# An attention and mixture-of-experts layer: ranks summed by TensorE, two TensorE waits a tile, two head buffers

## The chip, the cores and the metric

The kernel runs on one NeuronCore of one Trainium2 chip. The metric is the device time of one launch in microseconds (us). TensorE does matrix products, VectorE elementwise work and reductions, ScalarE functions, GpSimd further elementwise work and the indirect DMAs, SyncE issues most other DMAs. Each engine runs its own instructions in the order written and meets the others by semaphores.

## The reference

The inputs are x (16 sequences of 128 tokens, 256 channels, fp32), a context of the same shape, gate weights of eight heads, a router (256 to 8) and eight experts (256 to 1024 to 256).

```python
x = x + _L0_xattn_ref(_layernorm(x), ctx, ctx, ...)   # per head: C = (q kT / sqrt(32)) * D, D from gates,
                                                      # h = C / max(|sum C|, exp(-max_log_D)) v, then RMS norm
# _L0_ffn_ref, on t = _layernorm(x) as 2048 tokens:
logits = t @ switch_w + switch_b
route_prob = jax.nn.softmax(logits, axis=-1)
route_prob_max = jnp.max(route_prob, axis=-1)
routes = jnp.argmax(route_prob, axis=-1)
for e in range(n_experts):
    y = jax.nn.gelu(t @ w1[e] + b1[e]) @ w2[e] + b2[e]
    out = jnp.where((routes == e)[:, None], y, out)
x = x + out * route_prob_max[:, None]
```

## The kernel before

Everything is written out by hand for each engine; no scheduler moves anything. There are four stages.

Gates: the eight pairs of sequences are normed and turned, and the gates computed.

Attention: a loop over eight pairs, `attention(i)` on every engine. TensorE makes scores and head values; VectorE forms products, `divide()` (lines 1194 to 1211, the heads scaled into `heads`), `sum_squares()` (line 1215) and `stats_x1` (lines 1226 and 1230); ScalarE squares the heads and turns sums into scales (`square_heads`, `rms`, `rstd`); GpSimd's `residual` (lines 567 and 574) multiplies `heads` by the scale and adds it to the rows, except for the last pair, where VectorE does it (lines 1305 and 1311). TensorE then turns the new rows (`turn_x1`, line 947), ScalarE copies them (`x1_cols`, line 738), TensorE makes their logits (`route`, line 935), VectorE takes them (`late_logits`, line 1238). After the loop the last three pairs pass through these steps in an order of their own. `heads` is one buffer, so `divide()` of a pair waits until `residual` of the pair before has read it (`x1_ready`). Between its steps TensorE runs filler products, `idle(n, bank)`, of 128 by 512 (line 818), whose results nobody reads.

Routing: tokens are sorted by expert into 23 tiles of 128 slots (`TILES`; `TP` is 24), each tile with one expert. With token `p` of group `b` (16 groups of 128, `B`), VectorE makes the one-hot of the chosen expert, TensorE (lines 986 and 987) counts within each group the tokens before a token and the group's totals, and VectorE turns both into a position by a scan over groups and experts (lines 1350 to 1366). `at_place` (128 by 2048, line 1378, in two halves) marks the slot in a tile, `in_tile` (line 1372) the tile, `spread` (128 by 1536, GpSimd, line 620) is `in_tile` times the token number and the probability in three parts. Sixteen products (line 993) sum them to one table (`chosen`), from which VectorE makes `gather_u` (line 1390, `route_ready`). GpSimd then gathers token rows from DRAM, four tiles ahead.

Feed-forward: in step `s`, TensorE interleaves, for eight chunks `c`, six products of tile `s` with the first weights (`up`, line 1019) and two of tile `s - 2` with the second (`down`, line 1038); half way come four transposes of tile `s + 1` (`turn_tokens`, line 1006). Expert weights are addressed through registers, which are loaded from `tile_expert` four at a time (line 1047). ScalarE applies gelu (line 802); VectorE in each step runs `finish(s - 3)` (lines 1445 to 1453), `split_hidden(s - 1)` second half (lines 1430 and 1433), `tokens(s + 2)` (lines 1408 to 1416), `token_cols(s + 1)` (line 1423, `tokc_ready`) and `split_hidden(s)` first half. That order is fixed; in it, `tokc_ready` for tile `s` comes behind `finish(s - 4)` and `split_hidden(s - 2)`.

## Time and profile before

| | us |
|---|---|
| median of 3 runs | 315.82 (315.5 to 317.33) |
| profiled execution, its own time | 315.95 |
| span of its instructions | 314.2 |
| TensorE busy | 285.6 (91%) |
| VectorE busy | 247.7 (79%) |
| ScalarE busy | 180.3 (57%) |
| GpSimd busy | 135.3 (43%) |

The profile is of one execution, 0.13 us above the median; 1.75 us of its time lie outside the span. TensorE's busy time includes the filler products. Times within the trace count from the span's start. In rows, PE is TensorE's products, PEld its weight loads, DVE VectorE, ACT ScalarE, POOL GpSimd, SP SyncE; an engine's name with q (PEldq) is its sequencer.

### The profile page before, as it was taken

To read this page: it belongs to the slowest core of one execution; us is meant where nothing else is said; L and a number is where in the kernel's file an instruction comes from. 1 tells how busy PE (TensorE), PEld (TensorE's weight loads), DVE (VectorE), ACT (ScalarE), POOL (GpSimd) and SP (SyncE) were. 2 spreads that over 40 slices of the span, in tenths; PEclk is the share of its full clock that TensorE was granted. 3 is DMA by queue.
4 is the path that set the end of the run, shared out by engine and by line. 5 is a ranking of instruction groups with operands and counts; after the bars stand their busy time and mean duration, and the time that the engine had idled before them with its cause. 6 is when DMAs were issued, how large, how long until landed. Compare 5 with 4: busy or idle time off the path is not lost.

```text
span 314.2 us, 8118 instructions
## 1 busy us (share of the span) xinstructions
PE 285.6 (91%) x2407; PEld 202.6 (64%) x2419; DVE 247.7 (79%) x633; ACT 180.3 (57%) x353; POOL 135.3 (43%) x153
## 2 busy tenths in 40 slices
PE   6899897999999989788976999999999999999990
PEld 2898444566666756644435777777777777777750
DVE  4673555999999998866965888898898888988661
ACT  4565595999999998423001654455455455445420
POOL 7400035386585647330257135354354455332343
PEclk9999999999999999959997999999999999999996
DMA  6899488379552571104405303222213123112100
GB/s 153 288 331 351 157 315 281 94 258 311 175 199 64 189 235 51 36 34 138 165 14 155 99 22 53 50 36 42 52 27 55 35 36 51 25 22 25 19 10 0
DMA packets 30708, 36.56 MB, mean 116 GB/s; under 512 B 6016, under 2 KB 26688, under 8 KB 30544
## 3 DMA queue, kind: packets, MB, share of 16 engines
q1 hardware_dynamic: 23824, 29.82, 28.5%
q0 software_dynamic: 4416, 5.15, 10.1%
q10 hardware_dynamic: 2432, 1.11, 1.2%
q8 instruction: 23, 0.38, 0.5%
q14 instruction: 13, 0.11, 0.1%
HBM read 28.50 MB, written 8.47 MB: 118 GB/s over the span
## 4 chain that ended last, share of the span: by engine, by line
PE 64%; DVE 12%; DMA 6%; POOL 4%; issue 4%; ACT 4%; POOLq 1%; DVEq 0%; SPq 0%; ACTq 0%
PE psum L1019 20%; PE psum L1038 19%; PE psum L909 6%; PE psum L926 4%; PE psum L847 4%; POOL shared L586 3%; DMA shared<-decay_dram 3%; PE psum L818 2%; PE psum L935 2%; PE psum L901 2%; DMA weights<-in_L_ffn_w_dram 2%; DVE shared L1378 2%; PE psum L1006 2%; PE psum L899 1%; DMA out_dram<-shared,scatter_now 1%
## 5 line engine op out<-in xcount | busy, mean ns | idle before, releaser
L802 ACT ACTIVATE shared<-psum,b_cols,gelu_scale 128x128 f32<-128x128 f32 x184 | 69.3, 457 | 84.3 <-PE psum L1019 84.3
L1019 PEld LDWEIGHTS psum<-shared,weights 128*128 x1104 | 78.5, 99 | 25.9 <-issue 3.4
L1019 PE MATMUL psum<-shared,weights 128*128 128x128 f16 x1104 | 93.4, 222 | 1.9 <-DVE shared L1423 1.9
L1038 PE MATMUL psum<-weights,shared 128*128 x368 | 87.6, 327 | 0.9 <-issue 0.2
L640 POOL DMA_INDIRECT out_dram<-shared,scatter_now x23 | 41.6, 1810 | 63.2 <-DVE shared L1453 62.6
L586 POOL COPY shared<-weights 32x256 f32<-32x256 f32 x48 | 27.9, 582 | 44.6 <-PE psum L909 40.8
L1248 DVE SCALAR_TENSOR_TENSOR weights<-weights,weight_scale 128x2048 f16<-128x2048 f32 x16 | 38.0, 2377 | 2.4 <-ACT weights L731 2.4
L1433 DVE SCALAR_TENSOR_TENSOR shared<-shared,hidden_scale 128x512 f16<-128x512 f32 x46 | 34.6, 751 | 1.6
L731 ACT ACTIVATE weights<-weights,weight_scale 128x2048 f16<-128x2048 f32 x16 | 32.0, 2000 | 4.0 <-DVE weight_scale L1262 4.0
L926 PE MATMUL psum<-shared 128*128 128x96 f32 x256 | 31.4, 276 | 0.4 <-DVE shared L1179 0.4
L699 ACT ACTIVATE shared<-weights 128x2048 f16<-128x2048 f32 x16 | 30.6, 1912 | 1.7 <-DMA weights<-in_L_ffn_w_dram 1.7
L926 PEld LDWEIGHTS psum<-shared 128*128 128x128 f32 x256 | 30.0, 192 | 1.9 <-issue 1.0
L1038 PEld LDWEIGHTS psum<-weights,shared 128*128 128x128 f16 x368 | 26.7, 98 | 7.0 <-issue 1.7
L818 PE MATMUL psum<-mask,identb 128*128 128x512 bf16 x122 | 30.3, 395 | 0.4 <-issue 0.2
L627 POOL DMA_INDIRECT shared<-x_dram,gather_now x19 | 20.0, 1054 | 17.4 <-DVE shared L1416 10.7
L1430 DVE TENSOR_SCALAR shared<-shared,hidden_scale 128x512 f16<-128x512 f32 x46 | 22.4, 486 | 5.7 <-ACT shared L802 4.8
L1179 DVE SCALAR_TENSOR_TENSOR shared<-psum,shared 128x512 f32<-128x512 f32 x32 | 20.6, 683 | 6.4 <-ACT shared L723 3.7
L909 PE MATMUL psum<-shared,weights 128*128 128x512 f32 x48 | 23.7, 616 | 0.3
L818 PEld LDWEIGHTS psum<-mask,identb 128*128 128x128 bf16 x127 | 12.8, 103 | 13.5 <-issue 1.6
L723 ACT ACTIVATE shared<-psum 128x512 f32<-128x512 f32 x32 | 17.4, 588 | 2.2 <-PE psum L901 2.1
L567 POOL TENSOR_TENSOR shared<-shared,head_rms 128x512 f32<-128x512 f32 x7 | 10.7, 1523 | 18.4 <-ACT head_rms L753 18.3
L1445 DVE SCALAR_TENSOR_TENSOR shared<-psum,y_scale,shared 128x256 f32<-128x256 f32 x23 | 11.1, 484 | 8.7 <-PE psum L1038 6.5
(192 smaller groups left out, 373.4 us busy)
## 6 DMA issues: line engine op xcount, KB each, us to landing
weights<-in_L_ffn_w_dram SPq DMA_DIRECT2D x16, 1024.0 KB, 7.7
x_dram<-rows SPq DMA_DIRECT2D x8, 258.0 KB, 2.7
rows<-in_x_dram SPq DMA_DIRECT2D x8, 256.0 KB, 5.9
shared<-in_ctx_dram SPq DMA_DIRECT2D x8, 256.0 KB, 5.3
shared<-in_ctx_dram SPq DMA_DIRECT2D x16, 128.0 KB, 2.2
out_dram<-rows SPq DMA_DIRECT2D x1, 2048.0 KB, 8.0
late_dram<-weights ACTq DMA_DIRECT2D x4, 256.0 KB, 6.2
shared<-late_dram SPq DMA_DIRECT2D x4, 256.0 KB, 8.2
```

What stands on the lines that cost most here:

```text
L586: nc.gpsimd.tensor_copy(q_diag[own, b % 2, :].rearrange("p (k c) -> p k c", k=KC)[:, :, P * g:P * (g + 1)], columns_at(b)[own, 0:D].rearra ...
L640: pool.indirect_dma_start(out=out_f, out_offset=bass.IndirectOffsetOnAxis(ap=scatter_now[:, u:u + 1], axis=0), in_=y_tile[:, u % 2, :], in ...
L699: nc.scalar.activation(junk, raw(e)[:, HALF * j:HALF * (j + 1)], ACT.Square, accum_out=partial_sums[:, j:j + 1]).then_inc(sq_done, 1)
L731: nc.scalar.activation(part(e, W1HI + HALF * h, HALF), raw(e)[:, HALF * h:HALF * (h + 1)], ACT.Copy, scale=scale_of(e, h)).then_inc(hi_rea ...
L802: ins = nc.scalar.activation(hidden[:, q, P * c:P * (c + 1)], hidden_ps[q][c // 4][:, P * (c % 4):P * (c % 4 + 1)], ACT.Gelu_apprx_tanh, b ...
L818: nc.tensor.matmul(psum[:, bank, :], stationary, moving, start=True, stop=True)
L909: nc.tensor.matmul(score_ps[k], columns_at(b)[:, D + P * k:D + P * (k + 1)], q_diag[:, b % 2, G * P * k:G * P * (k + 1)], start=True, stop ...
L926: last = nc.tensor.matmul(target, decay[:, q, P * h:P * (h + 1)], moving, start=True, stop=True)
L1019: last = nc.tensor.matmul(hidden_ps[q][c // 4][:, P * (c % 4):P * (c % 4 + 1)], part(e, w_at + F * k + P * c, P), tok_cols[:, q, P * (KC * ...
L1038: last = nc.tensor.matmul(out_, hid16[:, q, FC * P * j + P * c:FC * P * j + P * (c + 1)], w, start=(c == 0 and j == 0), stop=(c == FC - 1 ...
L1248: nc.vector.scalar_tensor_tensor(part(e, W1LO + HALF * h, HALF), raw(e)[:, HALF * h:HALF * (h + 1)], scale_of(e, h), part(e, W1HI + HALF * ...
L1433: nc.vector.scalar_tensor_tensor(hid16[:, q, FC * P + a:FC * P + b], hidden[:, q, a:b], hidden_scale[:, ds(e, 1)], hid16[:, q, a:b], ALU.m ...
```

## The change

Seven things are edited.

- `heads` becomes `heads_ring`, two buffers; `divide()` of pair `j` waits for `x1_ready` of pair `j - 2`; `sum_squares()` gets a wait for `heads_normed` of pair `j - 1`, because `head_rms` is still one buffer.
- After the attention loop VectorE and ScalarE do their steps in another order, and TensorE's filler counts are others.
- The one-hot is made in three instructions after the subtraction in place of five, in bf16 at once.
- TensorE sums the one-hot of all earlier groups into the ranks (15 more products) and the totals over groups (16 products of 8 columns), so VectorE reads finished ranks. The slot in a tile is then known from the rank alone, and the tile from the run's start. `at_place` is one comparison of 128 by 2048.
- `spread` is made on VectorE, not on GpSimd; the numbers that GpSimd writes beforehand are smaller and written earlier (on `scores_done`).
- TensorE loads all 24 expert registers once.
- In the feed-forward TensorE waits in a tile for `tok_ready` and `tokc_ready`; the waits for `tokc_ready` of an older tile, `gelu_ready`, `y_ready` and both `hid_ready` are gone from the tiles that have an `up`. The two last steps, with `down` alone, wait for `hid_ready[1]` and `y_ready` at their start.

```diff
-        heads = r([2, D])
+        heads_ring = [r([2, D]) for _ in range(2)]
...
-            for j, n, m in ((PAIRS - 3, 0, 0), (PAIRS - 2, 2, 16), (PAIRS - 1, 2, 0)):
+            for j, n, m in ((PAIRS - 3, 0, 8), (PAIRS - 2, 2, 4), (PAIRS - 1, 2, 0)):
                 idle(n, 0)
                 pe.wait_ge(logits_read, j + 3)
                 route(j).then_inc(logits_done, 1)
...
             pe.wait_ge(onehot_ready, 1)
-            nc.tensor.matmul(rank_ps, before[:], onehot_b, start=True, stop=True)
-            nc.tensor.matmul(total_ps, onesb[:], onehot_b, start=True, stop=True).then_inc(ranks_done, 1)
-            idle(42, 3)
+            nc.tensor.matmul(rank_ps, before[:], onehot.rearrange("p b e -> p (b e)"), start=True, stop=False)
+            for b in range(B - 1):
+                last = nc.tensor.matmul(rank_ps[:, E * (b + 1):], onesb[:],
+                                        onehot[:, b, :].unsqueeze(1).broadcast_to([P, B - 1 - b, E]),
+                                        start=False, stop=(b == B - 2))
+            last.then_inc(ranks_done, 1)
+            for b in range(B):
+                last = nc.tensor.matmul(total_ps, onesb[:], onehot[:, b, :], start=(b == 0), stop=(b == B - 1))
+            last.then_inc(totals_done, 1)
+            idle(34, 1)
             pe.wait_ge(spread_ready, 1)
...
-            idle(22, 3)
+            idle(20, 1)
...
             def turn_tokens(s, q):
                 pe.wait_ge(tok_ready, s + 1)
-                if s >= 2:
-                    pe.wait_ge(tokc_ready, s - 1)
...
             def up(s, q, e, c):
-                if c == 0:
-                    pe.wait_ge(tokc_ready, s + 1)
-                    if s >= 2:
-                        pe.wait_ge(gelu_ready[1], s - 1)
...
             def down(s, q, e, c):
-                if c == 0 and s >= 2:
-                    pe.wait_ge(y_ready, s - 1)
-                if c % 4 == 0:
-                    pe.wait_ge(hid_ready[c // 4], s + 1)
...
-            expert_regs = [pe.alloc_register(f"expert{u}") for u in range(8)]
+            expert_regs = [pe.alloc_register(f"expert{s}") for s in range(TP)]
+            pe.reg_load(expert_regs, tile_expert[0:1, 0:TP])
...
                 if s < TILES:
+                    pe.wait_ge(tokc_ready, s + 1)
                     e_up = expert(s)
+                else:
+                    pe.wait_ge(hid_ready[1], s - 1)
+                    pe.wait_ge(y_ready, s - 3)
...
             divide, sum_squares = after_heads(PAIRS - 1)
+            divide()
             late_logits(PAIRS - 3)
+            sum_squares()
             stats_x1(PAIRS - 2)
-            divide()
-            sum_squares()
-            late_logits(PAIRS - 2)
             residual(PAIRS - 1)
             stats_x1(PAIRS - 1)
+            late_logits(PAIRS - 2)
             scales()
             late_logits(PAIRS - 1)
...
-            link(vec4, nc.vector.tensor_scalar(key, diff, 0.0, float(E), ALU.is_lt, ALU.mult))
-            link(vec4, nc.vector.tensor_tensor(key, key, expert_no, ALU.add))
-            link(vec4, nc.vector.tensor_reduce(smallest, by_tile(key), AX_X, ALU.min))
-            link(vec4, nc.vector.tensor_tensor(by_tile(onehot), by_tile(expert_no), wide(smallest), ALU.is_equal))
-            nc.vector.tensor_copy(onehot_b, onehot).then_inc(onehot_ready, 1)
+            link(vec4, nc.vector.scalar_tensor_tensor(key, diff, 0.0, below, ALU.is_ge, ALU.mult))
+            link(vec4, nc.vector.tensor_reduce(smallest, key, AX_X, ALU.min))
+            nc.vector.tensor_tensor(onehot, below, wide(smallest), ALU.is_equal).then_inc(onehot_ready, 1)
...
+            link(vec4, nc.vector.tensor_tensor(key, rank_ps.rearrange("p (b e) -> p b e", e=E), onehot, ALU.mult))
+            link(vec4, nc.vector.tensor_reduce(rank, key, AX_X, ALU.add))
+            link(vec4, nc.vector.tensor_copy(run_i, rank))
+            link(vec4, nc.vector.tensor_scalar(run_i, run_i, P.bit_length() - 1, None, ALU.logical_shift_right))
+            link(vec4, nc.vector.tensor_copy(run_of, run_i))
+            link(vec4, nc.vector.scalar_tensor_tensor(place16, run_of, -float(P), rank, ALU.mult, ALU.add))
+            nc.vector.tensor_tensor(at_place, place_no.unsqueeze(1).broadcast_to([P, B, P]),
+                                    place16.unsqueeze(2).broadcast_to([P, B, P]), ALU.is_equal)
```

TensorE behind the attention loop: L947 turns the rows of a pair, L935 makes the logits, L818 is filler. Before:

```order
L935 MATMUL psum<-router_w,shared 128x96 [waits ncols_ready,logits_read]
L935 MATMUL psum<-router_w,shared 128x96 x3
L947 MATMUL psum<-ident,rows 128x128 [waits ncols_ready,x1_ready]
L947 MATMUL psum<-ident,rows 128x128 x3
L818 MATMUL psum<-mask,identb 128x512 x2
L935 MATMUL psum<-router_w,shared 128x96 [waits ncols_ready,logits_read]
L935 MATMUL psum<-router_w,shared 128x96 x3
L818 MATMUL psum<-mask,identb 128x512 x16
L947 MATMUL psum<-ident,rows 128x128 [waits ncols_ready,x1_ready]
L947 MATMUL psum<-ident,rows 128x128 x3
L818 MATMUL psum<-mask,identb 128x512 x2
```

The same place of the changed kernel (its L937, L925 and L808):

```order
L925 MATMUL psum<-router_w,shared 128x96 [waits ncols_ready,logits_read]
L925 MATMUL psum<-router_w,shared 128x96 x3
L808 MATMUL psum<-mask,identb 128x512 x8
L937 MATMUL psum<-ident,rows 128x128 [waits ncols_ready,x1_ready]
L937 MATMUL psum<-ident,rows 128x128 x3
L808 MATMUL psum<-mask,identb 128x512 x2
L925 MATMUL psum<-router_w,shared 128x96 [waits ncols_ready,logits_read]
L925 MATMUL psum<-router_w,shared 128x96 x3
L808 MATMUL psum<-mask,identb 128x512 x4
L937 MATMUL psum<-ident,rows 128x128 [waits ncols_ready,x1_ready]
L937 MATMUL psum<-ident,rows 128x128 x3
L808 MATMUL psum<-mask,identb 128x512 x2
```

The sixteen fillers ahead of the last turn are four, and eight stand ahead of the turn of pair 6.

VectorE at the same place, from the last product split of the loop (L1248) on; L1199 to L1207 are `divide()`, L1238 takes logits, L1226 and L1230 are `stats_x1`. Before:

```order
L1248 SCALAR_TENSOR_TENSOR weights<-weights,weight_scale 128x2048 [waits hi_ready]
L1238 SCALAR_TENSOR_TENSOR logits<-psum,rows,router_bias 128x8 [waits rstd_ready,logits_done]
L1238 SCALAR_TENSOR_TENSOR logits<-psum,rows,router_bias 128x8
L1226 BN_STATS stat<-rows 128x6 [waits x1_ready,moments_done]
L1226 BN_STATS stat<-rows 128x6
L1230 BN_AGGR rows<-stat 128x2 [waits stats_done]
L1230 BN_AGGR rows<-stat 128x2
L1199 SCALAR_TENSOR_TENSOR head_norm<-psum,exp_negmax 128x8 [waits heads_done]
L1199 SCALAR_TENSOR_TENSOR head_norm<-psum,exp_negmax 128x8
L1199 SCALAR_TENSOR_TENSOR head_norm<-psum,head_norm 128x8 [waits post]
L1199 SCALAR_TENSOR_TENSOR head_norm<-psum,head_norm 128x8
L1202 TENSOR_SCALAR head_norm<-head_norm 128x16 [waits post]
```

and in the changed kernel (L1235 is the split, L1183 to L1192 are `divide()`):

```order
L1235 SCALAR_TENSOR_TENSOR weights<-weights,weight_scale 128x2048 [waits hi_ready]
L1183 SCALAR_TENSOR_TENSOR head_norm<-psum,exp_negmax 128x8 [waits heads_done]
L1183 SCALAR_TENSOR_TENSOR head_norm<-psum,exp_negmax 128x8
L1183 SCALAR_TENSOR_TENSOR head_norm<-psum,head_norm 128x8 [waits post]
L1183 SCALAR_TENSOR_TENSOR head_norm<-psum,head_norm 128x8
L1186 TENSOR_SCALAR head_norm<-head_norm 128x16 [waits post]
L1187 RECIPROCAL head_norm<-head_norm 128x16 [waits post]
L1192 TENSOR_TENSOR shared<-psum,head_norm 128x256 [waits x1_ready,post]
L1192 TENSOR_TENSOR shared<-psum,head_norm 128x256
L1225 SCALAR_TENSOR_TENSOR logits<-psum,rows,router_bias 128x8 [waits rstd_ready,logits_done]
L1225 SCALAR_TENSOR_TENSOR logits<-psum,rows,router_bias 128x8
L1202 TENSOR_REDUCE head_rms<-shared 128x16 [waits heads_normed,heads_squared]
```

`divide()` of the last pair stands ahead of the statistics of pair 6, which wait for GpSimd.

TensorE from the last `down` product of one feed-forward tile into the next; an ISA row is a register instruction that makes an address. Before:

```order
L1038 MATMUL psum<-weights,shared 128x512
L1050 ISA
L1019 ISA [waits gelu_ready1,tokc_ready]
L1019 MATMUL psum<-shared,weights 128x128 x2
L1019 ISA
L1019 MATMUL psum<-shared,weights 128x128 x2
L1019 ISA
L1019 MATMUL psum<-shared,weights 128x128
L1019 ISA
L1019 MATMUL psum<-shared,weights 128x128
L1038 ISA [waits hid_ready0,y_ready]
```

and changed (L1008 is `up`, L1022 is `down`):

```order
L1022 MATMUL psum<-weights,shared 128x512
L1031 ISA [waits tokc_ready]
L1008 MATMUL psum<-shared,weights 128x128 x2
L1008 ISA
L1008 MATMUL psum<-shared,weights 128x128 x2
L1008 ISA
L1008 MATMUL psum<-shared,weights 128x128
L1008 ISA
L1008 MATMUL psum<-shared,weights 128x128
L1022 ISA
```

One register row and three of the four waits are gone.

## Rows read from the trace of the kernel before

**Rows 1.** The page, part 4: the chain that ended last, shares by engine

```profile
PE 64%; DVE 12%; DMA 6%; POOL 4%; issue 4%; ACT 4%; POOLq 1%; DVEq 0%; SPq 0%; ACTq 0%
```

**Rows 2.** The chain behind the attention loop: start us, us, what

```profile
130.82 2.44 POOL shared L567
...
133.43 1.19 POOL rows L574
...
141.42 2.11 PE psum L818 x9
...
145.88 0.37 DVE logits L1238 x2
```

**Rows 3.** Timeline of VectorE there: start us, us, engine, line, operation, count

```profile
130.00 2.34 DVE L1248 SCALAR_TENSOR_TENSOR weights<-weights,weight_scale 128x2048 f16<-128x2048 f32 x1
...
136.67 0.76 DVE L1207 TENSOR_TENSOR shared<-psum,head_norm 128x256 f32<-128x256 f32 x2
...
140.16 0.69 DVE L1311 TENSOR_TENSOR rows<-rows,shared 128x512 f32<-128x512 f32 x1
...
141.91 0.14 DVE L1284 TENSOR_SCALAR scale_tmp<-square_sums 128x8 f32<-128x8 f32 x1
...
143.81 0.17 DVE L1295 TENSOR_TENSOR y_scale<-scale_tmp 128x8 f32<-128x8 f32 x1
```

**Rows 4.** Windows: stretch, length, busy time by engine, granted clock (PEclk), DMA

```profile
136.00:140.00 4.00, 3.69 (x13) 2.26 (x12) 2.94 (x10) 1.92 (x6) 0.21 (x2) 0.50 0.19 66
...
168.00:172.00 4.00, 3.16 (x32) 3.17 (x33) 1.77 (x6) 0.25 (x1) 3.25 (x3) 0.57 0.56 150
```

**Rows 5.** DMA issues: out<-in, queue, operation, count, KB each, us to landing

```profile
out_dram<-rows SPq DMA_DIRECT2D x1, 2048.0 KB, 8.0
```

**Rows 6.** Timeline of the routing, 148 to 162 us

```profile
148.15 0.23 DVE L1336 CAST shared<-shared 128x128 bf16<-128x128 f32 x1
...
155.28 3.82 POOL L620 TENSOR_TENSOR shared<-shared 128x1536 f16<-128x1536 f16 x1 [19.07 <-DVE shared L1372]
...
160.24 0.51 PE L993 MATMUL psum<-shared 128*128 128x96 f16 x8 [0.57 <-DVE shared L1378]
...
161.38 0.18 DVE L1390 TENSOR_SCALAR gather_u<-shared 128x24 uint32<-128x24 f32 x1
```

**Rows 7.** The two halves of `at_place`: duration ns min/median/max, first and last start

```profile
L1378 DVE TENSOR_TENSOR shared<-shared x2: 1225/2506/3786, 155.3 to 156.4; 128x1024 f16<-128x1024 f16 x2
```

**Rows 8.** Groups of VectorE, 146 to 162 us: busy us, mean ns | idle before

```profile
L1372 DVE TENSOR_TENSOR shared<-shared 128x384 f16<-128x384 f16 x1 | 0.6, 557 | 0.0
...
L1365 DVE TENSOR_TENSOR shared<-shared 128x128 f32<-128x128 f32 x1 | 0.3, 293 | 0.0
...
L1359 DVE TENSOR_TENSOR shared<-shared 128x8 f32<-128x8 f32 x1 | 0.2, 166 | 0.0
```

**Rows 9.** The chain at the start of the feed-forward

```profile
168.84 3.25 PE psum L1019 x30
```

**Rows 10.** The chain through one feed-forward tile

```profile
231.32 0.50 PE psum L1038 x2
231.82 0.34 PE psum L1019 x6
232.16 0.33 PE psum L1038 x2
...
237.09 0.50 PE psum L1038 x2
```

**Rows 11.** The transposes of the tiles, by line, 178 to 300 us

```profile
L1006 PE MATMUL psum<-ident,shared x80: 216/219/219, 181.2 to 292.5; 128*128 128x128 f16 x80
```

**Rows 12.** Sequencer records of the feed-forward, by line

```profile
L1047 PEldq TENSOR_LOAD <-tile_expert x5: 327/331/350, 181.2 to 274.7; - x5
...
L1015 PEldq EVENT_SEMAPHORE  x21: 51/51/51, 177.4 to 294.5; - x21
```

**Rows 13.** Groups of VectorE, 180 to 290 us: the head of each tile

```profile
L1445 DVE SCALAR_TENSOR_TENSOR shared<-psum,y_scale,shared 128x256 f32<-128x256 f32 x19 | 9.2, 484 | 6.7 <-PE psum L1038 6.1 <-issue 0.4
```

More of the change, by code:

```diff
@@ L179, in xattn_ffn_kernel @@
         r.at += B * 4 * TP // 2
+        in_tile = r([B, TP], F16)
+        assert r.at <= 2 * KC * G * P
+        r = Region(2 * KC * G * P + 2 * (D + HD))
+        place_no, slot_no = r([P], F16), r([TP], F16)
+        tile_no = r([32, E])
+        values = r([B, 4], F16)
+        expert_below, tile_edge = r([E]), r([B])
+        top, total, prob, smallest, rank, run_of, tile_f = (r([B]) for _ in range(7))
+        place16, tile16 = r([B], F16), r([B], F16)
+        run_i = r([B], I32)
+        diff, chance, key = (r([B, E]) for _ in range(3))
+        onehot = r([B, E], BF16)
+        counts, run_tiles, run_end, run_start, zeros8 = (r([E]) for _ in range(5))
+        edges = r([E, B])
+        slot_cmp = r([32, E])
+        tile_expert_f = r([32])
         chosen = r([4 * TP])
         target_f = r([TP])
+        assert r.at <= stage1_at
         gather_u = sb("gather_u", [P, TP], U32)
@@ L778, in _ @@
                 attention(i)
+            square_heads(PAIRS - 1)
+            x1_cols(PAIRS - 2)
+            rms(PAIRS - 1)
             rstd(2 * PAIRS - 2)
[L782 to L784 removed]
             x1_cols(PAIRS - 1)
@@ L1203, in divide @@
                     chain(nc.vector.reciprocal(head_norm[:], head_norm[:]))
-                    if not (isinstance(j, int) and j == 0):
-                        dve.wait_ge(x1_ready, j)
+                    if j >= 2:
+                        dve.wait_ge(x1_ready, j - 1)
+                    heads = heads_ring[j % 2]
                     for q in range(2):
@@ L1375, in _ @@
-            link(vec4, nc.vector.scalar_tensor_tensor(place16, tile_f, -float(P), position, ALU.mult, ALU.add))
-            for h in range(2):
-                half = slice(B // 2 * h, B // 2 * (h + 1))
-                nc.vector.tensor_tensor(at_place[:, half, :], place_no.unsqueeze(1).broadcast_to([P, B // 2, P]),
-                                        place16[:, half].unsqueeze(2).broadcast_to([P, B // 2, P]),
-                                        ALU.is_equal).then_inc(at_place_ready, 1)
+            link(vec4, nc.vector.tensor_tensor(key, rank_ps.rearrange("p (b e) -> p b e", e=E), onehot, ALU.mult))
@@ new lines, in _ @@
+            dve.wait_ge(totals_done, 1)
+            nc.vector.memset(zeros8, 0.0)
+            link(vec4, nc.vector.tensor_copy(counts, total_ps))
+            link(vec4, nc.vector.tensor_tensor(edges, tile_edge.unsqueeze(1).broadcast_to([P, E, B]),
+                                               counts.unsqueeze(2).broadcast_to([P, E, B]), ALU.is_lt))
+            link(vec4, nc.vector.tensor_reduce(run_tiles, edges, AX_X, ALU.add))
+            link(vec4, nc.vector.tensor_tensor_scan(run_end, run_tiles, zeros8, 0.0, ALU.add, ALU.add))
@@ new lines, in _ @@
+            link(vec4, nc.vector.tensor_tensor(run_start, run_end, run_tiles, ALU.subtract))
+            link(vec4, nc.vector.tensor_tensor(key, onehot, run_start.unsqueeze(1).broadcast_to([P, B, E]), ALU.mult))
+            link(vec4, nc.vector.tensor_reduce(tile_f, key, AX_X, ALU.add))
+            link(vec4, nc.vector.tensor_tensor(tile16, tile_f, run_of, ALU.add))
+            link(vec4, nc.vector.tensor_tensor(in_tile, slot_no.unsqueeze(1).broadcast_to([P, B, TP]),
+                                               tile16.unsqueeze(2).broadcast_to([P, B, TP]), ALU.is_equal))
@@ L1382, in _ @@
+            nc.vector.tensor_tensor(spread, in_tile.unsqueeze(2).broadcast_to([P, B, 4, TP]),
+                                    values.unsqueeze(3).broadcast_to([P, B, 4, TP]),
+                                    ALU.mult).then_inc(spread_ready, 1)
             link(vec4, nc.vector.tensor_tensor(slot_cmp, run_end.unsqueeze(1).broadcast_to([P, 32, E]), tile_no,
```

102 lines of the change are left out of this document (22 added, 80 removed).

## The prediction

> **What bounds the kernel now.** I read the chain of waits first, then the timeline at the places it names, then clock and sequencer records. TensorE holds 64% of the chain and VectorE 12% [rows 1]; the reader is to see that these shares lie in different stages. The change touches three.
>
> Between attention and routing, the chain runs through GpSimd's two steps of pair 6 (130.82 and 133.43 us), then through TensorE's sixteen fillers (the last nine took 2.11 us), before the last logits are taken at 145.88 [rows 2]. The rows that the last turn needs were ready at 140.85 [rows 3], 2.5 us before the fillers ended at 143.53. At 145.88 VectorE had been free since 143.98 [rows 3].
>
> In the routing VectorE is the chain: the one-hot is ready at 148.38, the last half of the products with `at_place` starts at 160.24, and `gather_u` is ready at 161.56, so 13.2 us from one-hot to gather [rows 6].
>
> In the feed-forward TensorE is the chain, and it never stands idle, but it isn't at its own pace. Inside a tile six `up` products take 0.34 us and two `down` products 0.33, a chunk 0.66 to 0.67; the group at the tile's first chunk takes 0.50 [rows 10]. Eight chunks (5.29) and four transposes (4 x 0.056 = 0.22) make 5.51 us. The period is (292.5 - 181.2 - 0.17)/19 = 5.85 us [rows 11].
>
> **The change, step by step. Last pair.** VectorE's last `lo` ends at 132.34 [rows 3]. `divide()`, which stood behind the wait for GpSimd, now starts there. It takes 1.8 us by the row that ends at 137.43 [rows 3]; it now runs beside GpSimd's first step, which ends at 133.26 [rows 2], where it can be held up between 0 and 0.9 us, and I add 0.4. Heads are ready at 134.55, not 137.43. From there to the rows it took 3.4 us (137.43 to 140.85) [rows 3]: square, sum, ScalarE's two steps, `residual`. The same steps follow now, but the statistics of pair 6 (about 1 us) stand ahead of `residual`, half of them beside ScalarE: 3.9, so the rows are ready at 138.45, not 140.85. A filler has 512 columns, where 768 take 0.33 us [rows 10], so 0.22. TensorE's eight (1.8) end before the rows of pair 6 come at 134.62 [rows 2], and its two plus four end at about 138.0. From the fillers' end to the logits it took 2.35 us (143.53 to 145.88) [rows 2], some 1.3 of it turn and copy: 139.8. Here something new is late: the last logits product may overwrite only once VectorE has taken pair 6's, which now stands behind the last statistics, at 139.9. The product ends at 141.05, but VectorE is in `scales()`, ten small ops of 2.07 us together [rows 3], until 142.0. That work was hidden by the fillers and is now on the path. Last logits at 142.05 for 145.88: **-3.8 us**. The store of the rows takes 8.0 us [rows 5]; it starts by 141 and is done by 149, before the gather asks at 155.
>
> The second head buffer in the loop: `divide()` loses a wait, but the statistics behind it wait for the same step, and no row shows VectorE standing for it there. 0. The new wait in `sum_squares()` is met by then: 0.
>
> **One-hot.** Two of seven ops go, at 0.23 each [rows 6] and 0.03 of link: **-0.5 us**.
>
> **Ranks and totals.** 31 products ahead of `ranks_done` and `totals_done` for one. At the pitch of the rows nearest to them, eight of 96 columns in 0.51 us with the last one's own 0.2 [rows 6], 16 take about 0.9 and the totals 0.9 more. VectorE has 1.4 us of probability steps between, unchanged, so the ranks are hidden; without that cover they would cost 1.0.
>
> **VectorE from one-hot to `spread`.** Probabilities (one op of 128 columns, five small) 1.4. Then rank: one op of 128 columns from PSUM, one reduction, four small ones, at 0.38, 0.32 and 0.21 each with its link, from 0.29 and 0.17 bare [rows 8]: 1.5. `at_place`: the first half took 1.225 us, the second 3.786 [rows 7], and the second ended 1.1 us after GpSimd's `spread` (155.28 + 3.82 = 159.10) [rows 6]. I read this as one engine holding the other up; alone, each half is worth 1.14 more, so 2.3. Then four ops of 128 columns (1.3), four small ones (0.8) and `in_tile` at 0.56 [rows 8]: 2.7. `spread` on VectorE, 1536 elements at the rate of `in_tile`: 0.56 + 1152/0.96 ns = 1.8. The products 0.9, the last copy and `gather_u` 0.5. Sum 11.1 for 13.2: **-2.1 us**. The bounds of `at_place` and `spread` together are 4.0 (first half's rate) and 13.3 us (the second half's 3.7 ns an element); I take the first, since the second half ran beside GpSimd and nothing does now. The 34 fillers (7.5 us behind 1.8 us of products) end 0.4 before `spread`, at the full clock.
>
> From `gather_u` to the first `up` at 168.84 [rows 9] nothing is edited but the register load. Four registers take 0.33 us on TensorE [rows 12]; 24 in one instruction cost between that and six times as much, 2.0. TensorE's 22 fillers behind 160.75 ended at 165.6, and the first transposes, with the copy behind them, come some 1.8 ahead of `up`, at 167.0. With two fillers fewer there are 1.8 us of cover: 0, or 0.2 at the upper bound; I take 0.
>
> **Feed-forward.** Three of the four waits at a tile's head go, and one more at the transposes. They had been met already, so nobody was waited for; what they cost is the sequencer's time. Where two semaphores are waited for, one has a record of its own (0.05 us, 21 times) [rows 12], and around it the next comes 0.1 later. Three of these and one register row are 0.4 us a tile, and the sequencer is close ahead of the array, since the loss comes through as 0.17 at the first chunk [rows 10]. The five register loads of 0.33 [rows 12] go too, 0.27 each on the path. What is left is the array's own 5.51. Who is late next? VectorE: its tile begins with L1445, which stood 6.7 us in 19 tiles, 0.35 a tile [rows 13], so its own work is about 5.85 - 0.35 = 5.5 less a bit of waiting for gelu: 5.45. The two are within 0.1 of each other; `tokc_ready` is given two thirds through VectorE's tile, so small delays of VectorE are absorbed. I take 5.54. Over the 21 tiles with both halves: 21 x 0.31 = **-6.5 us**. Bounds: 5.50 (-7.3) and 5.70 (-3.1). The end is fixed: the last `finish` waited for a scatter's landing, not for TensorE, so the half-tile wait that the last steps now make is covered.
>
> Here a rule speaks against the change. The rows show six products of 128 columns in 0.34 us, 57 ns each [rows 10]. The Trainium skill, "TensorE: Matmul & The Clock Gate", section Back-to-back issue gap, gives a sustained 81 ns for a product of 128 columns in a stream with weight loads. By that, a tile's 52 such products alone would be 4.2 us for the 2.9 of the rows, the array would be the bound with its waits hidden, and this term would be near 0 (309.6). The measured 57 ns decides against it.
>
> Sum: 3.8 + 0.5 + 2.1 + 6.5 = 12.9. Against the profiled execution's own 315.95, which is 0.13 above the median: **303.1 us**.
>
> **The rivals.** (a) VectorE takes over the feed-forward at 5.65 a tile, TensorE standing for `tokc_ready`. For: the two are 0.1 apart. Against: VectorE stood before every tile. Gain there 4.2: 305.4.
>
> (b) The removed waits were hidden, and only the loads go (5 x 0.27 = 1.4): 308.2. Against: the 0.50 at each tile's head. It is also what the rule of the Trainium skill above comes to.
>
> (c) TensorE's clock. It was at half level (1.2 GHz) from 136 to 140 us [rows 4], after the engine had stood for pair 6's rows. Eight fillers now fill that gap. If it falls all the same, the eight fillers take 1.8 more and the turn 0.6, and ScalarE's copy of pair 6, which stands ahead of pair 7's scale, is late by that: +2.5, 305.6. And it was low at the first `up` (0.57 in 168 to 172) [rows 4], thirty products in 3.25 us, 108 ns each [rows 9]. If that goes, -1.4: 301.7.
>
> (d) Wide 16-bit ops are slow on VectorE by themselves, as the second half was: +9.3, 312.4.
>
> (e) **Slower than before.** The clock stays low after the first `up`, ahead of which TensorE stands, now with two fillers fewer. At half level a tile costs 5.5 us more; it decides from 12.9/5.5 = 2.3 tiles, and five tiles give 330.6. For: the low clock there [rows 4]. Against: later products ran at 57 ns again [rows 10], with TensorE as busy as it will be.
>
> (f) The feed-forward and the routing don't move, the time stays within 1%: 314.
>
> **How the numbers follow.** Forecast (301.8 to 304.6) 0.51; (a) 0.14; (b) 0.11; (c) low clock 0.08, and its absence at the first `up` 0.07; (d) 0.03; (e) 0.03; (f) 0.03. The range 300.5 to 307.5 holds the forecast, (a) and both of (c), 0.80; its low end takes 5.50 a tile and the clock's gain. A measurement of this kernel tells about 1% from no change. Faster by over 1%: 0.94; within 1%: 0.03; slower: 0.03.
>
> **What the profile after would show.** Last logits taken near 142; one-hot to `gather_u` 11.1; GpSimd idle there, `at_place` near 2.2 and `spread` near 1.7 us; transposes 5.54 apart, no register load in the tiles, VectorE's idle before `finish` near 0.05. I am wrong if the head of a tile still shows 0.50, if TensorE stands for `tokc_ready`, or if the granted clock is low elsewhere.

## The result and the profile after

The changed kernel took 302.58 us (median of 4 runs, 301.62 to 308.1) where the kernel before took 316.14 in the same session: a ratio of 0.957, 95% interval 0.952 to 0.961. Forecast were 303.1, and 300.5 to 307.5 as the range. Ratios and intervals, here and below, leave out executions that took over 1.5% longer than the fastest of the same kernel. The profiled execution of the changed kernel was the 308.1 one; its span is 306.4 us, and what made it long lies in the attention phase, which the change hardly touches, so it is left aside here and taken up below.

The comparison therefore runs from one fixed point, the end of VectorE's last `lo`. First VectorE's timeline of the changed kernel behind it (start us, us, engine, line, operation):

```profile
135.63 2.34 DVE L1235 SCALAR_TENSOR_TENSOR weights<-weights,weight_scale 128x2048 f16<-128x2048 f32 x1
...
139.23 0.76 DVE L1192 TENSOR_TENSOR shared<-psum,head_norm 128x256 f32<-128x256 f32 x2
...
142.92 0.69 DVE L1299 TENSOR_TENSOR rows<-rows,shared 128x512 f32<-128x512 f32 x1
...
144.67 0.33 DVE L1225 SCALAR_TENSOR_TENSOR logits<-psum,rows,router_bias 128x8 f32<-128x8 f32 x2
144.91 0.16 DVE L1271 TENSOR_SCALAR scale_tmp<-square_sums 128x8 f32<-128x8 f32 x1
...
146.84 0.17 DVE L1282 TENSOR_TENSOR y_scale<-scale_tmp 128x8 f32<-128x8 f32 x1
146.93 0.35 DVE L1225 SCALAR_TENSOR_TENSOR logits<-psum,rows,router_bias 128x8 f32<-128x8 f32 x2
```

They answer to [rows 3] and [rows 2]. The last `lo` ends at 137.97, heads are ready 2.0 us later, and the rows of the last pair 5.6 us later (142.92 + 0.69). The last logits begin to be taken at 146.93, 8.96 us later; before it was 13.54 (132.34 to 145.88). There is no idle mark in the last three rows: VectorE itself, with `scales`, is what the last logits wait for. Then the routing and the first `up`, from the chain of the same kernel (start us, us, what):

```profile
151.78 2.29 DVE shared L1340
...
156.71 1.76 DVE shared L1356
...
159.71 0.19 DVE gather_u L1368
...
160.82 3.09 DMA shared<-x_dram,gather_u
...
167.18 3.23 PE psum L1008 x30
```

`at_place` (L1340) takes 2.29 us in one piece, `spread` (L1356) 1.76 on VectorE; they stand for 4.93 us of `at_place` (155.26 to 160.19) and GpSimd's 3.82 beside it [rows 6, 7]. The feed-forward in two views: the transposes by line, with first and last start, and one tile of the chain.

```profile
L999 PE MATMUL psum<-ident,shared x80: 219/219/219, 179.8 to 284.6; 128*128 128x128 f16 x80
```

```profile
216.56 0.33 PE psum L1022 x2
216.89 0.34 PE psum L1008 x6
217.22 0.33 PE psum L1022 x2
217.55 0.33 PE psum L1008 x6
217.88 0.33 PE psum L1022 x2
218.21 0.33 PE psum L1008 x6
218.54 0.22 PE psum L999 x4
218.77 0.33 PE psum L1022 x2
```

Eighty transposes are twenty tiles: (284.6 - 179.8 - 0.17)/19 = 5.51 us a tile where [rows 11] gave 5.85, and no group of `down` in this stretch takes 0.50 any more [rows 10]. The one register load that is left:

```profile
L1028 PEldq TENSOR_LOAD <-tile_expert x1: 1799/1799/1799, 159.9 to 159.9; - x1
```

The last group shows who is late next in a tile, VectorE's groups from 178 to 285 us:

```profile
L1423 DVE SCALAR_TENSOR_TENSOR shared<-psum,y_scale,shared 128x256 f32<-128x256 f32 x19 | 9.2, 483 | 2.2 <-PE psum L1022 1.9
```

VectorE still stands before a tile's first step, 2.2 us in 19 tiles (6.7 before [rows 13]). So its own tile is about 5.4 us (5.51 - 2.2/19), and TensorE, at 5.50, is the bound.

### The profile page after: what moved, and what is told of

It reads as the page before. It is cut to its first block, busy times and chain, and to the rows that moved or that the text cites. A ratio compares the mean times of both kernels' runs of the same rounds, so it can differ in the third digit from the quotient of the medians.

```text
span 306.4 us, 8056 instructions
## 1 busy us (share of the span) xinstructions
PE 280.8 (92%) x2423; PEld 203.3 (66%) x2435; DVE 244.9 (80%) x626; ACT 180.1 (59%) x353; POOL 132.5 (43%) x152
## 4 chain that ended last, share of the span: by engine, by line
PE 69%; DVE 13%; POOL 5%; DMA 5%; issue 4%; ACT 1%; POOLq 1%; ACTq 0%; DVEq 0%; SPq 0%
PE psum L1008 20%; PE psum L1022 19%; PE psum L899 9%; POOL shared L588 5%; PE psum L837 5%; PE psum L916 4%; DMA shared<-decay_dram 3%; PE psum L808 2%; PE psum L891 2%; PE psum L925 2%; PE psum L999 2%; PE psum L889 1%; PE psum L824 1%; PE psum L827 1%; DMA shared<-late_dram 1%
## 5 line engine op out<-in xcount | busy, mean ns | idle before, releaser
L1008 PEld LDWEIGHTS psum<-shared,weights 128*128 x1104 | 77.8, 99 | 24.8 <-issue 2.5
L1008 PE MATMUL psum<-shared,weights 128*128 128x128 f16 x1104 | 92.3, 222 | 2.2 <-DVE shared L1401 2.2
L1022 PE MATMUL psum<-weights,shared 128*128 x368 | 87.5, 326 | 0.6 <-DVE shared L1411 0.6
L1235 DVE SCALAR_TENSOR_TENSOR weights<-weights,weight_scale 128x2048 f16<-128x2048 f32 x16 | 38.3, 2395 | 5.2 <-ACT weights L720 5.2
L1022 PEld LDWEIGHTS psum<-weights,shared 128*128 128x128 f16 x368 | 28.7, 98 | 3.0 <-issue 1.0
L808 PE MATMUL psum<-mask,identb 128*128 128x512 bf16 x108 | 25.3, 379 | 0.4 <-issue 0.2
L899 PE MATMUL psum<-shared,weights 128*128 128x512 f32 x48 | 25.2, 649 | 0.2
L808 PEld LDWEIGHTS psum<-mask,identb 128*128 128x128 bf16 x113 | 11.0, 100 | 10.6
L837 PE MATMUL psum<-shared,weights 128*128 128x96 f32 x128 | 17.2, 281 | 0.0
```

What stands on the lines that cost most here:

```text
L808: nc.tensor.matmul(psum[:, bank, :], stationary, moving, start=True, stop=True)
L837: last = nc.tensor.matmul(gates_ps[q][:, 0:GW], columns_of(t)[:, P * k:P * (k + 1)], gate_w[:, k, :], start=(k == 0), stop=(k == 2 * KC - 1))
L899: nc.tensor.matmul(score_ps[k], columns_at(b)[:, D + P * k:D + P * (k + 1)], q_diag[:, b % 2, G * P * k:G * P * (k + 1)], start=True, stop ...
L1008: last = nc.tensor.matmul(hidden_ps[q][c // 4][:, P * (c % 4):P * (c % 4 + 1)], part(e, w_at + F * k + P * c, P), tok_cols[:, q, P * (KC * ...
L1022: last = nc.tensor.matmul(out_, hid16[:, q, FC * P * j + P * c:FC * P * j + P * (c + 1)], w, start=(c == 0 and j == 0), stop=(c == FC - 1 ...
L1235: nc.vector.scalar_tensor_tensor(part(e, W1LO + HALF * h, HALF), raw(e)[:, HALF * h:HALF * (h + 1)], scale_of(e, h), part(e, W1HI + HALF * ...
```

## Experiments

Line numbers differ a little from kernel to kernel; the names are the same. So that the parts can be added, this table gives each profiled execution from one step to the next, in us: the end of the last `lo`; from there to the end of the step that takes the last logits (0.35 us behind its start, which was used above); to the first rank product on TensorE; to the end of `gather_u`; to the start of the transposes of the last tile; to the end of the span. "Dips" counts stretches of 3.4 us at half clock ahead of the last `lo`; one of 6.8 us counts as two.

| kernel | last `lo` | logits | rank | `gather_u` | last turn | end | `lo` to end | dips |
|---|---|---|---|---|---|---|---|---|
| before | 132.3 | 13.90 | 2.20 | 13.13 | 130.7 | 21.9 | 181.9 | 0 |
| e2 registers | 131.5 | 13.54 | 2.20 | 13.14 | 128.9 | 21.9 | 179.7 | 0 |
| e3 waits | 131.4 | 14.38 | 2.20 | 13.14 | 124.8 | 22.5 | 176.9 | 0 |
| e4 heads | 134.1 | 9.31 | 2.20 | 13.13 | 131.1 | 21.9 | 177.6 | 2 |
| e5 fillers | 133.7 | 11.91 | 2.20 | 13.11 | 131.3 | 21.9 | 180.4 | 1 |
| e6 routing | 132.8 | 13.50 | 1.68 | 10.92 | 131.4 | 21.9 | 179.4 | 1 |
| e7 spread | 133.3 | 13.96 | 2.20 | 12.40 | 131.3 | 21.9 | 181.8 | 1 |
| changed | 138.0 | 9.31 | 1.68 | 10.92 | 124.5 | 21.9 | 168.4 | 3 |
| changed, again | 135.9 | 9.31 | 1.67 | 10.91 | 124.7 | 22.2 | 168.8 | 3 |
| e1 one buffer | 134.9 | 10.43 | 1.68 | 10.91 | 124.6 | 21.9 | 169.5 | 2 |
| e8 last waits | 131.6 | 9.31 | 1.67 | 10.92 | 124.3 | 21.6 | 167.8 | 0 |
| e9 scales late | 133.6 | 8.63 | 1.67 | 10.91 | 124.7 | 22.5 | 168.4 | 1 |
| e10 more fillers | 131.5 | 9.30 | 1.67 | 10.91 | 124.0 | 21.9 | 167.8 | 0 |
| e11 together | 132.7 | 8.63 | 1.68 | 10.91 | 124.2 | 21.6 | 167.0 | 1 |

**Four parts, each alone on the kernel before.** Register loads (e2):

```diff
-            expert_regs = [pe.alloc_register(f"expert{u}") for u in range(8)]
+            expert_regs = [pe.alloc_register(f"expert{s}") for s in range(TP)]
+            pe.reg_load(expert_regs, tile_expert[0:1, 0:TP])
...
-                        if s % 4 == 2:
-                            load_experts(s + 2)
```

> The kernel before with one part of the change: TensorE loads all expert numbers once ahead of the feed-forward, its waits a tile stay. If TensorE's instruction stream is what holds a tile at 5.85 us (the prediction), each of the five loads that go gives back about 0.27 us: 1.0 to 1.6 us less, and the transposes of the tiles that had a load stand closer to 5.76 us. If the loads lay hidden in the array's own time: 0. If the one load of 24 registers (1.8 us in the changed kernel) isn't covered here, 0.5 to 1.8 us of this is lost again, and it shows before the first up step.

Measured: 0.996 of before (0.992 to 1.000). The row of the transposes:

```profile
L1006 PE MATMUL psum<-ident,shared x80: 216/219/219, 180.1 to 289.4; 128*128 128x128 f16 x80
```

(289.4 - 180.1 - 0.17)/19 = 5.74 a tile. Tile by tile, before had 5.70 to 5.79 and every fourth 6.06 to 6.14; here every tile has 5.69 to 5.78. So a load costs some 0.3 us in its tile, as much as its own record (0.33), and all of it comes through. The waits (e3), with the loads kept by fours:

```diff
-                if c == 0:
-                    pe.wait_ge(tokc_ready, s + 1)
-                    if s >= 2:
-                        pe.wait_ge(gelu_ready[1], s - 1)
...
-                if c == 0 and s >= 2:
-                    pe.wait_ge(y_ready, s - 1)
-                if c % 4 == 0:
-                    pe.wait_ge(hid_ready[c // 4], s + 1)
...
                 if s < TILES:
+                    pe.wait_ge(tokc_ready, s + 1)
                     e_up = expert(s)
+                else:
+                    pe.wait_ge(hid_ready[1], s - 1)
+                    pe.wait_ge(y_ready, s - 3)
```

> The kernel before with one part of the change: TensorE waits once a tile (twice for the two tiles after the last up steps) in place of six times, and the expert numbers are loaded by fours as before. By the prediction's sum the terms add: 21 x 0.31 less the loads' 1.4, so 5.1 us less. Theory now: the tile is the longer of the instruction stream (5.76 before, about 5.4 without the waits, plus 0.27 every fourth tile) and the array (5.50), so that the loads hide once the waits are gone: 6.0 to 6.5 us less. If the waits were hidden and only the loads cost: 0.

Measured: 0.980 (0.975 to 0.985), 6.3 us, an interval that holds 5.1 as well. The trace tells more:

```profile
L1004 PE MATMUL psum<-ident,shared x80: 219/219/219, 181.0 to 286.0; 128*128 128x128 f16 x80
```

(286.0 - 181.0 - 0.17)/19 = 5.52, the tile of the changed kernel, although the five loads are still in. This tells the two readings apart: a tile lasts as long as the longer of TensorE's instruction stream and its array. With the waits the stream is longer and each load is paid in full; without them the array is (5.50), and a load every fourth tile goes into the slack. The parts don't add: e2 gives 1.3 us by the medians and 1.8 by the traces (130.7 to 128.9), and nothing on top of e3.

Was anybody really waited for? These are the steps of VectorE in the kernel before ahead of the tile whose first `up` product starts at 242.30:

```profile
235.90 0.75 DVE L1433 SCALAR_TENSOR_TENSOR shared<-shared,hidden_scale 128x512 f16<-128x512 f32 x1
238.24 0.35 DVE L1453 TENSOR_SCALAR shared<-shared,probs 128x256 f32<-128x256 f32 x1
239.04 0.75 DVE L1433 SCALAR_TENSOR_TENSOR shared<-shared,hidden_scale 128x512 f16<-128x512 f32 x1
240.82 0.42 DVE L1423 COPY shared<-psum 128x512 f16<-128x512 f16 x1
```

The first line gives `hid_ready[0]` for this tile's `down`, the second `y_ready`, the third the `hid_ready[1]` that is asked for only in the middle, the fourth `tokc_ready`. Counted through the semaphores of tiles 4 to 22, the removed waits at a tile's head had been met for 3.6 us or more, and only the kept `tokc_ready` is close, at 0.9 us or more. So it is the cost of waits that are already met which goes.

The heads (e4), with single-buffer code replaced by `heads_ring`, the order behind the loop on VectorE and ScalarE, and `(PAIRS - 3, 0, 8), (PAIRS - 2, 2, 4)` as in the change, and the routing (e6), as in the change:

> The kernel before with one part of the change: the two buffers of normed heads with the new order behind the attention loop on VectorE and ScalarE, and fillers of 8 and 4 for 0 and 16; routing and feed-forward as before. The prediction has 3.8 us less, the two traces 4.6 (8.96 for 13.54 us from the last lo to the last logits). A rival: what is won in front of the routing is lost because the first expert's weights or the gather are late: under 1 us less.

> The kernel before with one part of the change: the routing (one-hot by one comparison, ranks from 15 more matmuls, spread on VectorE), and nothing else. The prediction: 0.5 at the one-hot and 2.1 from the one-hot to gather_u, 2.6 us less. The rival that VectorE's spread costs what GpSimd's did: 0 to 0.5 us less. The terms of the four kernels of this call, if they add, give the whole difference of 13.6 us.

Measured: e4 0.986 (0.981 to 0.991), 4.5 us; e6 0.992 (0.989 to 0.996), 2.4 us. In the table e4 has the 9.31 us of the changed kernel up to the last logits, and e6 its 1.68 and 10.92. Behind `gather_u` both are somewhat slower than before, 131.1 and 131.4 us for 130.7, and so are e5 and e7 (131.3). The difference lies in the first tiles, where TensorE stood 1.0 to 1.3 us for VectorE's `token_cols` in these four profiles and 0.43 in that of before; why it varies was not tried. By the medians 6.3 + 4.5 + 2.4 = 13.2 us, against 13.7 for the whole change, with over 1 us of uncertainty on each term. By the traces, from the last `lo` to the end, 5.0 + 4.3 + 2.5 = 11.8 against 13.5: the three parts account for most of the gain. The 1.7 us that are missing lie in columns that vary from one profile to the next; in e3 the last logits and the end are 0.5 and 0.6 us later than before.

**What the gain of the last pair is made of.** Fillers only (e5), on the kernel before:

```diff
-            for j, n, m in ((PAIRS - 3, 0, 0), (PAIRS - 2, 2, 16), (PAIRS - 1, 2, 0)):
+            for j, n, m in ((PAIRS - 3, 0, 0), (PAIRS - 2, 2, 4), (PAIRS - 1, 2, 0)):
```

> The kernel before with one number changed: 4 fillers in place of 16 ahead of the turn of the last pair on TensorE. If the fillers alone made the last turn late (they ended 2.5 us after the rows it needs), the last logits come 1.9 to 2.5 us sooner, the smaller value if the ten small steps of scales, which ended at 143.98, are next: about 1.9 us less. A rival: the stand that opens up lowers TensorE's clock in the turn and the last products, and nothing is left: 0.

Measured: 0.998 (0.994 to 1.001), which hardly tells 2 us from 0. The trace does: 11.91 us in place of 13.90. The five other kernels with the old fillers have 13.50 to 14.38, so the fillers are worth 1.6 to 2.5. The clock at half level, which the rival named, is there, and was there before; in both kernels TensorE had stood 2.20 us for the rows of pair 6. Windows of this kernel (the granted clock is the third number from the right):

```profile
134.00:138.00 4.00, 1.97 (x6) 1.00 (x6) 1.98 (x13) 0.88 (x3) 3.27 (x8) 0.68 0.03 10
138.00:142.00 4.00, 3.70 (x12) 2.26 (x12) 3.01 (x7) 1.26 (x4) 0.00 (x0) 0.50 0.19 66
```

The same stage in e4, with eight fillers where TensorE stood:

```profile
134.00:138.00 4.00, 3.22 (x18) 1.55 (x17) 3.43 (x14) 1.50 (x4) 3.71 (x8) 1.00 0.14 49
138.00:142.00 4.00, 3.65 (x25) 2.48 (x25) 3.65 (x16) 1.64 (x6) 0.00 (x0) 1.00 0.19 66
```

All six kernels with the old order have that dip, all eight with the new one have none. One buffer again, on the changed kernel (e1):

```diff
-        heads_ring = [r([2, D]) for _ in range(2)]
+        heads_ring = [r([2, D])] * 2
...
-                    if j >= 2:
-                        dve.wait_ge(x1_ready, j - 1)
+                    if j >= 1:
+                        dve.wait_ge(x1_ready, j)
```

> The changed kernel with one buffer of normed heads in place of two: the last divide and those in the loop wait for GpSimd's residual again, the order of steps and the fillers stay. The prediction gave the second buffer the start at the last lo's end (137.9 in place of GpSimd's end at 140.2, of which 1.0 us is late for the step that writes the heads): 1.0 us slower. What I expect now: scales ends 0.8 us after the last route products, so that 0.2 to 0.3 us of it come through; in the loop 0. If the buffer is what the whole gain of the last pair hangs on: 3.8 to 4.6 us slower.

Measured: 0.963 (0.957 to 0.970) of before, which overlaps the 0.952 to 0.961 of the changed kernel, so here too the trace has to tell. The step that writes the heads, with what it waited for:

```profile
137.24 0.76 DVE L1192 TENSOR_TENSOR shared<-psum,head_norm 128x256 f32<-128x256 f32 x2 [1.15 <-POOL rows L576]
```

The table has 10.43 for 9.31, so the whole 1.1 us comes through and none hides behind `scales`: that expectation of mine was wrong, because `scales` runs on VectorE itself, behind the steps that got later. Of the 4.6 us of the last pair the fillers are about 2.0 (e5, on the kernel before), the buffer 1.1 (e1, on the changed one), and 1.5 are left. They are the new order together with the full clock, by subtraction: no run has one without the other.

**GpSimd and VectorE (e7).** On the kernel before, `spread` on VectorE behind `at_place`, GpSimd's step gone:

```diff
-            nc.gpsimd.tensor_tensor(spread, in_tile.unsqueeze(2).broadcast_to([P, B, 4, TP]),
...
+            dve.wait_ge(in_tile_ready, 1)
+            nc.vector.tensor_tensor(spread, in_tile.unsqueeze(2).broadcast_to([P, B, 4, TP]),
```

> The kernel before with one step moved: spread is computed by VectorE behind both halves of at_place, not by GpSimd beside them. If the second half took 3.8 us because the two engines held each other up (the prediction), it now takes 1.15 like the first, spread 1.8 behind it, and gather_u comes 0.9 us sooner. If a wide 16-bit step of VectorE is slow by itself, the second half stays at 3.8 and the kernel is 1.8 us slower.

Measured: 0.999 (0.995 to 1.003). The halves of `at_place`, which answer to [rows 7]:

```profile
L1373 DVE TENSOR_TENSOR shared<-shared x2: 1216/1220/1224, 156.4 to 157.5; 128x1024 f16<-128x1024 f16 x2
```

1216 and 1224 ns in place of 1225 and 3786. The second half was slow only beside GpSimd. `gather_u` comes 0.7 us sooner (12.40 for 13.13, where 0.9 was expected), too little for the timed runs. The rule in the Trainium skill, "SBUF — State Buffer", section SBUF: two separate sides, is that an instruction of VectorE with two inputs in SBUF and one of GpSimd that reads SBUF share one pair of ports as an exclusive lock, which the first to start holds for its whole instruction. The trace agrees: before, the second half ended 1.1 us after GpSimd's step did [rows 6], about its own time (1.22).

**Against what was left.** Three changes to the changed kernel, and all of them together. The last waits (e8):

```diff
-                    pe.wait_ge(hid_ready[1], s - 1)
+                    pe.wait_ge(hid_ready[0], s - 1)
                     pe.wait_ge(y_ready, s - 3)
...
+                    if s >= TILES and c == FC // 2:
+                        pe.wait_ge(hid_ready[1], s - 1)
```

> The changed kernel with the waits of the last two down steps split again: the first half of the hidden rows is waited for at their start, the second half in the middle. If the 0.59 us that TensorE stood in the last tile is on the path (not covered by the landing of the last scatter, as the prediction had it), the last finish comes 0.3 us sooner, and its idle time of 1.83 us before it falls to about 1.5; if it is covered: 0.

Measured: 0.955 (0.950 to 0.961) of before. The last `finish` of the changed kernel, then of e8:

```profile
298.55 0.48 DVE L1423 SCALAR_TENSOR_TENSOR shared<-psum,y_scale,shared 128x256 f32<-128x256 f32 x1 [1.83 <-PE psum L1022]
```

```profile
291.56 0.48 DVE L1425 SCALAR_TENSOR_TENSOR shared<-psum,y_scale,shared 128x256 f32<-128x256 f32 x1 [1.53 <-DMA out_dram<-shared,scatter_now]
```

In the changed kernel it waited for TensorE, with the split waits for the landing of a scatter again, 0.30 us sooner. But that landing took 3.23 us here and 4.07 in e9, where the joined waits cost nothing: the loss is 0 to 0.3, by the execution, and the timed runs don't show it.

`scales` behind the routing (e9; the call moves ahead of the wait for `route_ready`), and more fillers (e10):

```diff
-            idle(20, 1)
+            idle(25, 1)
...
             turn_tokens(0, 0)
+            idle(6, 3)
```

> The changed kernel again, beside the three below. 302.6 us, 0.955 to 0.96 of before. If the clock dips of the attention phase are a matter of the execution and not of the change, its last lo lies between 131 and 135 us like that of eight of the other kernels, not at 138 as in the profiled execution before.

> The changed kernel with the ten small steps of scales moved from between the last two logits to the end of the routing, where VectorE stands 3.4 us for the first gathered rows. If they are what is late last (they ended 0.7 us behind the last route products), the last logits come 0.65 us sooner after the last lo, and nothing is lost at the gather: 0.6 to 0.7 us less. If ScalarE or the first gelu waits for them: 0.

> The changed kernel with 25 fillers in place of 20 behind the chosen products, and six more between the first tile's transposes and its first up step. In all ten profiled executions so far TensorE's clock was at half level for about 3.4 us from the first up step on. If it fell because TensorE had stood 1.5 us twice before, it stays full: 30 up products in 1.7 us in place of 3.2, and 1.4 to 1.7 us less. If it falls all the same (for the load that starts then, or for what lies further back): 0, or 0.3 slower where a filler is still running when the rows come.

> The changed kernel with the split waits at the end, scales behind the routing and the further fillers. The three lie in three stages and add: 0.3 + 0.65 + 1.4 to 1.7 = 2.4 to 2.7 us less than the changed kernel if the clock stays, 0.95 less if it doesn't.

Measured, of before: the changed kernel 0.959 (0.952 to 0.965), e9 0.959 (0.953 to 0.965), e10 0.952 (0.946 to 0.957), e11 0.951 (0.945 to 0.956), or 304.8, 303.6, 302.1 and 301.5 us. e9 takes 0.68 us from the way to the last logits, as expected, and VectorE still stood 1.2 us at the gather. But from the last `lo` to the end it has the 168.4 us of the changed kernel, and the timed runs show no gain: in this profile the last scatter landed later. In e10 the clock stays full at the first `up`, the only pair of kernels (with e11) where it does. Windows at the first `up` steps of e8, then of e10:

```profile
160.00:164.00 4.00, 3.27 (x34) 3.28 (x35) 1.64 (x6) 0.36 (x2) 3.24 (x3) 0.57 0.57 158
```

```profile
160.00:164.00 4.00, 3.83 (x47) 2.89 (x46) 2.03 (x7) 1.00 (x3) 3.21 (x3) 1.00 0.52 160
```

But the stretch from `gather_u` to the last turn gets only 0.5 to 0.7 us shorter than in the two profiles of the changed kernel, and 0.3 shorter than in e8 (124.3), not 1.4 to 1.7; in e11 it is 124.2. The timeline of TensorE in e10 says why:

```profile
160.71 2.62 PE L1008 MATMUL psum<-shared,weights 128*128 128x128 f16 x30 [0.17 <-DVE shared L1402]
163.16 0.39 PE L999 MATMUL psum<-ident,shared 128*128 128x128 f16 x4
163.38 4.24 PE L1008 MATMUL psum<-shared,weights 128*128 128x128 f16 x48
```

```profile
L1008 PEldq FUSED_REGOPS  x33: 46/46/46, 163.0 to 167.4; - x33
```

At full clock 48 products take 4.24 us, 88 ns each, where in a full tile six take 0.33 to 0.34, some 56 ns each. With them go 33 register records in 4.4 us, one every 0.13 us; in the full tiles of this trace 156 (124 and 32 by the two lines) in 21.2 us, one every 0.14. I read this as the instruction stream being the bound in the tiles that have no `down` yet, whatever the clock; no run takes the register records away, so this is argued, not shown.

e11 takes 167.0 us from the last `lo` to the end where the changed kernel has 168.4 and 168.8, 1.4 to 1.8 less. Expected were 2.4 to 2.7 with the clock kept; what is missing is the clock's share, which e10 had already shown to be small. By the medians of the same session it is 3.2 us ahead of the changed kernel, but the two intervals overlap; the traces, which leave the dips of the attention phase out, are the better witness. It is the lowest of all by both, though not clear of e8 and e10.

## Why the prediction was right, and where it wasn't

**Last pair (forecast -3.8, measured -4.6).** The mechanism holds: `divide` starts at the last `lo`'s end, TensorE's fillers are no longer late, `scales` is. What was mis-sized is mainly the way to the rows: they were ready 5.6 us after the last `lo` and not 6.1, 0.2 of it in `divide()` (2.0 for 2.2) and 0.3 from the heads to the rows (3.6 for 3.9). From the rows to the start of `scales` it took 1.30 (143.61 to 144.91) for 1.45, and from there to the last logits 2.0 for 2.15. These are 0.75 us, all on one side.

**Two buffers.** Nothing shows in the loop, as forecast: among the profiles without a dip the last `lo` ends at 131.5 and 131.6 us with two buffers (e10, e8) and at 131.4 to 132.3 with one. Behind it the price of the wait is 1.1 us (e1).

**One-hot (-0.5).** Measured 2.20 to 1.68, in every kernel with the new routing.

**One-hot to `gather_u` (-2.1).** Measured 13.13 to 10.92. `at_place` 2.3 and `spread` 1.8 were given, 2.29 and 1.76 found, and e7 shows why the old second half was slow. Moving `spread` accounts for 0.7 of the 2.2; the rest is VectorE's shorter chain around it, which no run takes by itself. The ranks are hidden. Behind `spread` the forecast counted 0.9 for the sixteen products. They are no longer than that, but VectorE's own three steps to `tile_expert` last 1.0 us beside them (158.47 to 159.47), and the copy of the table stands behind those: the size came out right with another step on the path.

**Register load.** 1.80 us for 24 registers, close to the upper bound of 2.0 and not to the four registers' 0.33; it lay behind running fillers (159.9 us), so the term 0 stands by its cover alone.

**Feed-forward (5.54 a tile forecast, 5.51 measured; -6.5 forecast).** From `gather_u` to the last turn, 130.7 became 124.5 us, -6.2: 19 x 0.34 = 6.5 less 0.3 in the first tiles. A tile gained more than forecast and fewer tiles than the 21 of the sum gained it, so that the total came out near is in part luck. Five waits go from a tile, one more than the sum counted: it left out `hid_ready[1]` in the middle. That the waits cost the sequencer's time although they were met is shown by e3 and by the times at which they were met, and that the loads did too, while the waits stood, by e2. The loads and the waits are not two terms that add: with either gone the other costs less, and within the array's bound of 5.50 that made no difference to the sum. Rival (a) missed by little: VectorE has 0.1 us a tile left. Rival (b) is refuted by e3.

**The end (0).** "Covered" was too much: the joined waits cost up to 0.3 us (e8).

**The clock (rival c).** Its first half was a fear that didn't come: in all eight kernels with the eight fillers the clock stayed full there. Its second half, -1.4 if the clock stays at the first `up`, needed further fillers, and then the stretch to the last turn was 0.1 to 0.7 us shorter (124.0 and 124.2 in e10 and e11, 124.3 to 124.7 in the five others with this feed-forward).

**The other rivals.** (d) is refuted: `at_place` took 2.29 us in one piece. (e) needed a clock that stays low behind the first `up`; it was at half level for 3.4 us from 167.5 on and full from there to the last tiles. (f) asked for the old tile and the old routing, and both moved.

Sum by the changed kernel's profile: 4.6 + 0.5 + 2.2 + 6.2 = 13.5 us from the last `lo` to the end, for 12.9 forecast; the term that was most off is the last pair.

## What to carry to other kernels

When TensorE never stands idle and still isn't at its array's pace, count its instruction stream: here a semaphore wait that was already met and had a record of its own cost about 0.1 us, a load of four registers about 0.3, and taking out some of them hid the others, up to the array's own time. Fillers belong where the engine stands, and no more of them than the stand is long; sixteen in the wrong place cost about 2 us, and with eight in the right one the clock stayed full. Compare profiles from a fixed step on, not by their spans, where one phase varies by itself.

## What was not expected

TensorE's clock in the attention phase. Row PEclk of the page, forty slices of the span, for the changed kernel, for its second profile, and for e10:

```profile
PEclk9999998999999998799999899999999999999996
```

```profile
PEclk9999997799999999899998899999999999999996
```

```profile
PEclk9999999999999999999999999999999999999996
```

Dips near 50 and 120 us are in some executions and not in others. Each is about 3.4 us at half level, 1.7 us of work lost. In the table the last `lo` ends at 131.4 to 132.3 without one, at 132.7 to 133.7 with one, at 134.1 and 134.9 with two, at 135.9 and 138.0 with three. So the 308.1 us of the first profile are in the main these dips, and the timed runs fit: in e8 the fastest, 301.1 us, had a mean granted clock of 0.984 and the slowest, 303.9, one of 0.973. That they are a good part of the 1% by which timed runs of one kernel differ is likely, not shown. From 48 to 52 us, where the first dip of the changed kernel begins (51.4), TensorE was busy 1.99 of 4 us; in e8, which has none, 3.26 of the same 4. What lets TensorE stand longer there in one execution than in another wasn't tried; the changed kernel may have more of them (3, 3, and 2, 0, 1, 0, 1 in its variants, against 0, 0, 0, 2, 1, 1, 1), but fourteen profiles don't settle that.
